# Second-layer attention masks as 0/1 factors on the probabilities, on VectorE and GpSimd, in a two-layer transformer kernel on one Trainium2 core

## The diff under test

The product that adds the mask in PSUM goes, and with it the tile `hide`. After exp, each diagonal block of `pr` is multiplied in place by a 0/1 mask from the constants: blocks of even key/value heads on VectorE, those of odd heads on GpSimd. The value products of a diagonal quad wait for both engines' masks instead of for the exps. VectorE meets its masks in steps in which it had nothing before, GpSimd likewise.

```diff
+        even_ok = signal("even_ok", diagonal(2, 0) // 2)
+        odd_ok = signal("odd_ok", diagonal(2, 0) // 2)
...
+        def mask_block(engine, a, i):
+
+            block = pr[:, i % PRS, :].rearrange("p (h q) -> p h q", h=GH)
+            return engine.tensor_tensor(block, block, c(("causal", "local")[a])[:, None, :].broadcast_to([P, GH, P]),
+                                        ALU.mult)
...
     (GpSimd, back)
-                    yield from idle(ATT_STEPS[a] - 2 * a)
+                    yield from idle(6 + a)
+                    for i, (g, qt, kt) in enumerate(blocks(a)):
+                        if g % 2 == 1:
+                            if qt == kt:
+                                pool.wait_ge(e_ok.sem, e_ok.at(r, first(a) + i + 1))
+                                mask_block(nc.gpsimd, a, i).then_inc(odd_ok.sem, 1)
+                            yield
+                    yield from idle(ATT_STEPS[a] - 2 * a - (6 + a + len(blocks(a)) // 2))
...
     (TensorE, scores)
-                                                qT[rows, g // 2, :, qt * P:(qt + 1) * P], start=True, stop=(qt != kt),
-                                                skip_group_check=True)
-                        if qt != kt:
-                            last.then_inc(s_ps.sem, 1)
-                    for k, (g, qt, kt) in enumerate(pair):
-                        if qt == kt:
-                            nc.tensor.matmul(pb[:, k, :], ident_b[:], hide[:, a, None, :].broadcast_to([P, GH, P]),
-                                             start=False, stop=True, skip_group_check=True).then_inc(s_ps.sem, 1)
+                                                qT[rows, g // 2, :, qt * P:(qt + 1) * P], start=True, stop=True)
+                        last.then_inc(s_ps.sem, 1)
...
     (TensorE, values)
-                    pe.wait_ge(e_ok.sem, e_ok.at(r, first(a) + KV * n + KV))
+                    if qt == kt:
+                        pe.wait_ge(even_ok.sem, even_ok.at(r, diagonal(a, KV * n + KV) // 2))
+                        pe.wait_ge(odd_ok.sem, odd_ok.at(r, diagonal(a, KV * n + KV) // 2))
+                    else:
+                        pe.wait_ge(e_ok.sem, e_ok.at(r, first(a) + KV * n + KV))
...
     (VectorE, attention1)
-                yield
-                yield from idle(len(blocks(a)) // 2 - 1)
+                for i, (g, qt, kt) in enumerate(blocks(a)):
+                    if g % 2 == 0:
+                        if qt == kt:
+                            dve.wait_ge(e_ok.sem, e_ok.at(r, first(a) + i + 1))
+                            mask_block(V, a, i).then_inc(even_ok.sem, 1)
+                        yield
```

More of the change, by code:

```diff
@@ L92, in first, with diagonal @@
     return sum(len(blocks(b)) for b in range(a))
+def diagonal(a, i):
+    return sum(qt == kt for b in range(2) for n, (g, qt, kt) in enumerate(blocks(b)) if b < a or b == a and n < i)
 def layers(nc, x, consts, w, out, where):
@@ L227, in layers @@
         ident_b = sb("ident_b", [P, P], BF)
-        hide = sb("hide", [P, 2, P], BF)
         v1 = sb("v1", [P, NT, KV, 32])
@@ L1115, in _ @@
             V.tensor_copy(ident_b[:], ident)
-            for a, name in enumerate(("causal", "local")):
-                V.tensor_scalar(hide[:, a, :], c(name), 30000.0, -30000.0, ALU.mult, ALU.add)
             V.memset(v1[:], 0.0).then_inc(ready, 1)
```

## The program it belongs to

```python
def sdpa(q, k, v, mask):
    scores = jnp.einsum('bhqd,bhkd->bhqk', q, k) / np.sqrt(HD).astype(np.float32)
    scores = jnp.where(mask, scores, jnp.float32(-1e+30))
    probs = jax.nn.softmax(scores, axis=-1)
    return jnp.einsum('bhqk,bhkd->bhqd', probs, v)
...
x = x + global_latent_attn(rmsnorm(x, norm1_w), ...)   # causal = i[:, None] >= i[None, :]
x = x + local_gqa_attn(rmsnorm(x, norm2_w), ...)       # (diff >= 0) & (diff < 32)
```

## Where the time went without the edit

| | before |
|---|---|
| time, median of 3 runs (us) | 1560.07 |
| lowest, highest (us) | 1554.81, 1567.38 |
| profiled execution, its own time (us) | 1558.93 |
| span of the profiled execution (us) | 1557.2 |
| PE busy | 1133.3 us, 73% |
| PE weight loads busy | 716.7 us, 46% |
| DVE busy | 848.1 us, 54% |
| ACT busy | 562.7 us, 36% |
| POOL busy | 90.4 us, 6% |

### Profiler output for the unedited kernel

One profiled execution on the slowest core, in us unless ns is written; L12 is line 12 of the kernel. 1 busy time (PEld: TensorE's weight loads), 2 busy tenths in 40 slices (PEclk: granted clock), 3 DMA queues, 4 the chain that ended last, 5 costly groups with the idle time before them and its releaser, 6 DMA issues.

```text
span 1557.2 us, 24104 instructions
## 1 busy us (share of the span) xinstructions
PE 1133.3 (73%) x7352; PEld 716.7 (46%) x7352; DVE 848.1 (54%) x2835; ACT 562.7 (36%) x1352; POOL 90.4 (6%) x100
## 2 busy tenths in 40 slices
PE   3499747888389766887489864997578884897554
PEld 2355534556345543555355552555345553455511
DVE  2632565556755655556645665546755567456422
ACT  1322314522354314433255315443245233542141
POOL 0100010000100001000100001000100001000000
PEclk9555768878699777788698786797877786997555
DMA  4100010000100010000100001000100001000000
GB/s 141 48 1 1 4 48 1 1 9 1 48 1 1 8 27 23 1 2 8 48 1 1 9 1 48 1 1 8 48 1 1 5 1 48 1 2 4 0 1 3
DMA packets 9889, 23.71 MB, mean 15 GB/s; under 512 B 4140, under 2 KB 6797, under 8 KB 7885
## 3 DMA queue, kind: packets, MB, share of 16 engines
q1 hardware_dynamic: 9381, 21.08, 4.6%
q0 software_dynamic: 384, 1.05, 0.2%
HBM read 20.95 MB, written 1.18 MB: 14 GB/s over the span
## 4 chain that ended last, share of the span: by engine, by line
issue 81%; PE 6%; POOL 5%; DVE 4%; ACT 2%; DMA 1%; SPq 1%; POOLq 0%; DVEq 0%
POOL q_far_t L514 1%; POOL rstd L505 1%; DMA out<-fin 1%; POOL q_turn_f L454 1%; PE pb L750 1%; SPq L478 1%; POOL rsx L505 1%; PE pb L730 0%; PE pb L819 0%; POOL q_turn_f L456 0%; POOL q_turn_f L455 0%; ACT hid L1057 0%; PE pb L731 0%; PE pb L803 0%; PE pb L766 0%
## 5 line engine op out<-in xcount | busy, mean ns | idle before, releaser
L1259 DVE CUSTOM_DVE_ANT_0 sc<-pa,cst 128x208 f32<-128x208 f32 x128 | 48.0, 375 | 196.1 <-PE pa L676 194.1
L775 PE MATMUL pb<-ident_b,q_terms 128*128 128x128 bf16 x256 | 31.7, 302 | 134.9 <-DVE k_terms L462 133.3
L730 PE MATMUL pb<-xbT,w 128*88 128x256 f32 x320 | 110.1, 430 | 12.9 <-DVE hid L1311 12.8
L980 ACT ACTIVATE probs<-sc,neg_top 128x208 f32<-128x208 f32 x128 | 59.9, 468 | 162.8 <-DVE neg_top L1262 162.8
L1250 DVE TENSOR_TENSOR got<-pa,rank_turn 96x512 f32<-96x512 f32 x128 | 87.3, 682 | 43.0 <-PE pa L666 43.0
L731 PE MATMUL pb<-xbT,w 128*88 128x256 f32 x320 | 106.3, 417 | 0.0
L987 ACT ACTIVATE probsT<-pa 128x384 f32<-128x384 f32 x128 | 62.8, 490 | 118.9 <-PE pa L687 117.9
L1057 ACT ACTIVATE hid<-pb 128x512 f32<-128x512 f32 x160 | 86.1, 590 | 35.6 <-PE pb L810 30.3
L666 PE MATMUL pa<-idx_rows,k_split 96*96 96x512 bf16 (+1 forms) x288 | 94.6, 443 | 0.8 <-ACT q_far L967 0.8
L775 PEld LDWEIGHTS pb<-ident_b,q_terms 128*128 128x128 bf16 x256 | 25.1, 140 | 148.9 <-issue 126.3
L1009 ACT ACTIVATE th<-pb 88x512 f32<-88x512 f32 x80 | 46.6, 591 | 115.1 <-PE pb L731 115.0
(11 more groups left out here) (249 smaller groups left out, 2311.6 us busy)
## 6 DMA issues: line engine op xcount, KB each, us to landing
idx_rows<-idx_dram SPq DMA_DIRECT2D x8, 1024.0 KB, 7.2
idx_rows<-idx_dram SPq DMA_DIRECT2D x8, 768.0 KB, 5.1
w<-in_w SPq DMA_DIRECT2D x3, 880.0 KB
x_next<-in_x SPq DMA_DIRECT2D x8, 128.0 KB, 2.1
out<-fin POOLq DMA_DIRECT2D x8, 128.0 KB, 2.3
cst<-in_consts SPq DMA_DIRECT2D x1, 626.0 KB, 3.8
wpj<-in_wpj SPq DMA_DIRECT2D x1, 352.0 KB, 2.6
hid<-in_turns SPq DMA_DIRECT2D x2, 136.0 KB, 4.0
```

The lines of the kernel that those rows point to most:

```text
L730: nc.tensor.matmul(bank[:, 0:S], w1[:, 2 * k + j, :], xbT[:], start=True, stop=True)
L775: last = nc.tensor.matmul(pb[:, bank, h * P:(h + 1) * P], q_terms[:, t, h, 2 * pair:2 * pair + 2, :].rearrange("p g c -> p (g c)"), ident_ ...
L980: nc.scalar.activation(probs[:, u % 2], sc[:, u % 2], ACT.Exp, bias=neg_top[:, u % 2:u % 2 + 1], scale=SCALE0, accum_out=total[:, u % 2:u ...
```

## A guess before measuring

No engine was taken as always busy; PE, ACT and DVE hand one loop around in fixed order. Terms -3.5 + 3.2 + 2 = +1.7 us a row, 13 us in eight, cut to +8 for overlap: 1568 us, range 1540 to 1600.

## On the chip

Change in run time: +8.4%.

The kernel became slower: 1686.73 us (median of 5 runs, 1676.37 to 1730.52) against 1559.24 us before. The ratio is 1.084, with a 95% interval of 1.078 to 1.090. The forecast was 1568 us, between 1540 and 1600.

What follows compares the result with a forecast made beforehand.

Steps and rivals of the forecast that it cites:

- The products' removal saves 3.5 us a row: Score-to-exp path: two mask products hold PE 0.44 us, so eight pairs removed save 3.5 us a row, 28 us in eight.
- VectorE gives back 3.2 us a row at four masks between maximum and normalisation: First layer: about four DVE masks a row delay normalisation 1.2 us each, some 0.4 hidden, costing 3.2 us a row.
- GpSimd exposes 0.5 us at each of four quads, 2 us a row: Diagonal quads: last odd mask ends 1.8 us after its exp; 0.5 us taken as exposed, four times, 2 us a row.
- VectorE stalls beside GpSimd, priced in the range: DVE seems to stall beside GpSimd: 1.48 us for a 128x256 product taking GpSimd 0.90; priced only inside the range.
- PE's order is the real limit, then 28 us come off: Rival: masks hide in idle time and 28 us come off whole, 1532 us; faster by over 1% had chance 0.24.

## Looking back

### Why the prediction was wrong

The prediction said 1568 us, with 0.38 for slower by over 1%; the kernel took 1687 us, 8.4% more (ratio 1.078 to 1.090).

**The main cause.** TensorE runs longer at 1.2 GHz. The change takes 128 products from places where TensorE, at the head of the causal attention at least, had to wait for ScalarE anyway, and puts waits for VectorE and GpSimd beside them; the products that are left then run at half rate for longer. In the profiled run of the kernel after, the slowest of its five, TensorE's idle time grew by 39.5 us and its busy time by 132 us, with fewer products. In a kernel that differs only in where two of VectorE's masks stand, and whose time is that of the median (1685 us), the idle time grew by 41 us and the busy time by 78 us. So slower products are about two thirds of the loss, and waits by their own length about one third. The granted clock went from 0.763 in the profiled run before to 0.697 in the median run. The shown links: the mask products taken away with nothing in their place cost 2.2% (1588 us against 1554 on the same chip), with TensorE busy 18 us longer on 43 us less work; eight unneeded products a row, put into one of the waits, took a kernel with all the factors from 1685 to 1629 us, with its busy time down by 57 us and its idle time as it was. The page "TensorE: Matmul & The Clock Gate" of the Trainium skill says under "What's actually happening" that "the default state is throttled, and activity releases the throttle"; by that rule a lighter TensorE can be a slower one, and the traces agree: a granted clock of 0.742 with the 128 products gone, for 0.763 before, and of 0.753 with 64 unneeded products, for 0.704 without.

**The products' removal saves 3.5 us a row.** This is the step that failed, sign and size. The prediction read 0.44 us for a pair from the timeline, and ScalarE's 30.3 us of waiting for mask products as a sign that they were on the path. But scores come every 1.94 us without them and came every 1.96 us with them, at the head of the causal attention: there ScalarE was the one that set the pace. Over the whole kernel ScalarE's wait for scores fell only from 35.6 to 23.9 us, and the sum had no term for what the emptier TensorE does to its clock. Removal alone was worth +34 us, not -28.

**VectorE gives back 3.2 us a row at four masks between maximum and normalisation.** The place was right as one of several. The size has a slip: an exp that ends at 301.77 us and a mask of 0.69 us put the normalisation that began at 301.56 us 0.9 us later, not 1.2. The masks themselves took 0.69 us, as forecast. But the worst place was missed: the two first causal masks stand ahead of the first layer's one-hot compares, which start at 250.09 us of the trace where they had started at 241.24, and TensorE waits 3.44 us for them. With VectorE's products kept but neither their waits for exps nor TensorE's wait for them, the kernel took 1644 us; by the ratios (1.061 for 1.084) these waits are worth some 35 us, 4 a row, and some 25 us of it is idle time of TensorE (439 us idle, for 463 to 465 with the waits). That the sum of 3.2 comes near this is partly luck, as it was worked out from another place. Still, moving only those two masks behind the compares left it at 1685 us, since a wait of 2.15 us for GpSimd came in their place.

**GpSimd exposes 0.5 us at each of four quads, 2 us a row.** Factors on GpSimd alone, mask products on the other heads, took 1632 us, 4.7% more than before. That is 9 us a row, the lower clock behind the 64 products gone included, for a forecast of 2. GpSimd's product was quicker than forecast (1.11 us, not 1.77, which was read from a product of other tiles). A wait of 0.77 us was like the one forecast, but its price was not 0.77 us: the products behind it ran at half rate, and that kernel's TensorE was idle 4 us more and busy 77 us more than before.

**VectorE stalls beside GpSimd, priced in the range.** Right in kind. The normalisation of 128x208 takes 0.33 us alone and 0.97 us where a GpSimd mask runs beside it (28 of 128), and the first compare 2.11 for 1.38 us. The mean of the normalisation over all 128 went from 328 to 468 ns, 18 us in all on VectorE. The Trainium skill, "GPSIMD Engine Reference", "Key points", says that GpSimd shares its SBUF interfaces with VectorE, with contention for instructions that take two inputs from SBUF or run in a two-port mode. The trace agrees for two inputs: in 7 of 64 cases VectorE's mask, begun while GpSimd made one, took 1.58 us for 0.69. The normalisation has one input and was stretched too; in which mode it ran no run here shows.

**PE's order is the real limit, then 28 us come off.** The strongest rival to the other side fell with the first step. The strongest rival on the slow side, a fall of the clock, was not among the rivals at all, though the profile before had the granted clock at 0.76 on average and two levels in every row.

**What stays open.** The three shares (products gone 2.2%, VectorE's waits and TensorE's for it about 2.2%, the rest GpSimd's masks and VectorE's work beside them, about 4%) are differences between kernels whose clocks fall at different places. Twelve unneeded products ahead of the wait for the compares changed nothing that can be measured (1692 us): the clock stayed up across that wait and fell seven microseconds later at another, and the wait kept its length. So the shares are not shares that can be had back one by one. For GpSimd's part the clock is inferred from busy time (77 us more, with 4 us more idle); no run filled that wait. Nor did a run put unneeded products into the kernel before, which might gain as well. And the stage of 73 products behind the causal attention took about 9 us in some rows and 13.0 us in others of one execution; what decides between the two was not found.

### What to carry to other kernels

Before taking products from TensorE, look whether they fill a wait and what the granted clock is there: where TensorE changes between its two levels, a removed product or a wait under a microsecond can cost far more than its own length, and in stages that the change doesn't touch. A stretch read in one row of one trace can be the exception: look at the same stretch in every row. Before putting work with a wait on an engine that two streams share in a fixed order, list what stands right behind it in the other stream. In the profile after, compare TensorE's busy time, not only its idle time: more busy time with fewer products is the clock.

### What the runs showed of the hardware

- The clock can fall behind short gaps. A gap of 0.77 us, after one of 1.02 us that ended three microseconds before, stood ahead of the fall with GpSimd's factors alone. Before the change the products behind gaps of 1.04 and 0.31 us at the same place still ran at the higher clock; there it fell behind the next gap, of 1.31 us.
- At the lower clock a stretch of 73 products took 13.0 us, with no idle time, for 8.4 us at a granted clock of 0.95 (7.7 us of it busy).
- Unneeded products can pay: 64 of 128x512 in bf16, 1.9 us a row, gave 56 us back (1685 to 1629 us). Ninety-six at another wait gave nothing (1692 us).
- A GpSimd product of 128x512 with a broadcast mask took 1.11 us, beside VectorE's masks 2.46 us; VectorE's took 0.69 us, beside GpSimd's 1.58 us.
